# Storing and reloading the split queries and keys part by part

## The diff under test

Each part has a semaphore of its own for its store (e_pout becomes a list of three), and each store waits for its own part only. The loads are issued in the order in which their parts land, and query groups that hold the same part are filled by one transfer whose source is repeated (three, two and one groups, of 192, 128 and 64 KB). ScalarE and VectorE wait, before they overwrite a part, for the store of that part alone. The key transfers keep their sizes; the arithmetic is the same.

```diff
--- before.py
+++ after.py
@@ -250,7 +250,8 @@
         e_qkps, e_cos, e_qkrot, e_sin, e_qk = (event("e_qkps"), event("e_cos", 2, 0), event("e_qkrot", 1, 0),
                                                event("e_sin", 2, 0), event("e_qk"))
         e_split = event("e_split", 4)
-        e_pout, e_qs, e_ku = event("e_pout", 3, by=16), event("e_qs", 6, by=16), event("e_ku", 3, by=16)
+        e_pout = [event(f"e_pout{part}", by=16) for part in range(3)]
+        e_qs, e_ku = event("e_qs", 3, by=16), event("e_ku", 3, by=16)
         e_km = event("e_km", 2, 4)
         e_vps, e_v = event("e_vps"), event("e_v")
         e_amm, e_amax = event("e_amm", *AUNITS), event("e_amax", *AUNITS)
@@ -460,26 +461,39 @@
                         keep_x(i - 2)
                     if s1:
                         b, o = i + 2, (ph + 2) % 3
-                        wait(sp, e_split, L, b)
-                        wait(sp, e_qs, L, b - 3)
-                        wait(sp, e_ku, L, b - 3, own=w_sp)
-                        for part in range(3):
+                        def part_out(part):
+                            wait(sp, e_split, L, b, (1, 3, 4)[part])
                             sp.dma_start(parts_dram[o, :, part].rearrange("q p t -> p q t"),
                                          PARTS[:, part, :].rearrange("p (q t) -> p q t", q=2)
-                                         ).then_inc(e_pout.sem, 16)
-                        wait(sp, e_pout, L, b, own=w_sp)
-
-                        wait(sp, e_km, L, b - 1, own=w_sp)
-                        for t0, n in ((0, 3), (3, 2), (5, 1)):
+                                         ).then_inc(e_pout[part].sem, 16)
+
+                        def keys_in(t0, n):
                             src = parts_dram[o, 1, TERMS_K[t0]:TERMS_K[t0] + n]
                             sp.dma_start(KU[PAIR * t0:PAIR * (t0 + n), :, :].rearrange("p c t -> p (c t)"),
                                          src.rearrange("a (r c) t -> (a r) (c t)", c=NC8)).then_inc(e_ku.sem, 16)
+
+                        def queries_in(t0, n):
+                            src = parts_dram[o, 0, TERMS_Q[t0]].rearrange("(r c) t -> r (c t)", c=NC8)
+                            sp.dma_start(QS[PAIR * t0:PAIR * (t0 + n), o, :, :].rearrange("p c t -> p (c t)"),
+                                         src.unsqueeze(0).to_broadcast([n, PAIR, NC8 * T])).then_inc(e_qs.sem, 16)
+
+                        wait(sp, e_qs, L, b - 3)
+                        wait(sp, e_ku, L, b - 3, own=w_sp)
+                        part_out(0)
+                        part_out(1)
+                        wait(sp, e_pout[0], L, b, own=w_sp)
                         wait(sp, e_cmm, L, b - 3)
                         wait(sp, e_amm, L, b - 3, own=w_sp)
-                        for t in range(NT):
-                            sp.dma_start(QS[PAIR * t:PAIR * (t + 1), o, :, :].rearrange("p c t -> p (c t)"),
-                                         parts_dram[o, 0, TERMS_Q[t]].rearrange("(r c) t -> r (c t)", c=NC8)
-                                         ).then_inc(e_qs.sem, 16)
+                        wait(sp, e_km, L, b - 1, own=w_sp)
+                        queries_in(0, 3)
+                        keys_in(5, 1)
+                        part_out(2)
+                        wait(sp, e_pout[1], L, b, own=w_sp)
+                        queries_in(3, 2)
+                        keys_in(3, 2)
+                        wait(sp, e_pout[2], L, b, own=w_sp)
+                        keys_in(0, 3)
+                        queries_in(5, 1)
 
                 def load_gb(b):
 
@@ -667,7 +681,7 @@
                     if s1 and s == 4 - L:
 
                         wait(act, e_qk, L, i + 2)
-                        wait(act, e_pout, L, i + 1)
+                        wait(act, e_pout[0], L, i + 1)
                         nc.scalar.activation(PARTS[:, 0, :], QK[:, :], ACT.Copy).then_inc(e_split.sem, 1)
                     if s == 1 and L == 1 and (not isinstance(i, int) or i + 3 < NB):
                         weigh(i + 3)
@@ -681,6 +695,7 @@
                     if s1 and s == 5 - L:
 
                         wait(act, e_split, L, i + 2, 2)
+                        wait(act, e_pout[1], L, i + 1)
                         nc.scalar.activation(PARTS[:, 1, :], RES[:, :], ACT.Copy).then_inc(e_split.sem, 1)
                     if s2 and s == 9:
                         wait(act, e_nmT, L, i + 1)
@@ -1300,6 +1315,7 @@
                     if s1 and (s, k) == (5, 0 if L else 3):
 
                         wait(dve, e_split, L, i + 2, 3)
+                        wait(dve, e_pout[2], L, i + 1)
                         v.tensor_tensor(PARTS[:, 2, :], RES[:, :], PARTS[:, 1, :], ALU.subtract
                                         ).then_inc(e_split.sem, 1)
                     if s5 and (5, 2) <= (s, k) <= (8, 0):
```

## The computation

```python
h = layernorm(x) * (1 + ca) + sa
q, k, v = (h @ Wq.T + bq), (h @ Wk.T + bk), (h @ Wv.T + bv)     # 16 heads of 8
q, k = rope(q) * scale, rope(k)
dots = einsum("bnih,bnjh->bnij", q, k)                         # causal mask
o = einsum("bnij,bnjh->bnih", softmax(dots), v)
x = x + ga * (o @ Wo.T + bo)
x = x + gb * moe0(layernorm(x) * (1 + cb) + sb)                # top 2 of 8 experts
# layer 1: 32 half heads of 4 without rope, differential attention, then top 1 of 8 experts
```

## The kernel as it stood

| | before |
|---|---|
| median of three runs | 2490.38 us |
| profiled execution, and its span | 2482.36 us, 2480.4 us |
| PE, DVE, ACT, POOL busy | 78%, 69%, 55%, 54% |
| chain that ended last: PE, DVE, DMA, SPq | 36%, 18%, 14%, 7% |
| of it DMA QS<-parts_dram and DMA parts_dram<-PARTS | 2%, 3% |
| PE L820, first layer 0 product: idle before it | 78.2 us, 73.0 of them ended by DMA QS<-parts_dram |
| DVE L1327, masking of the keys: idle before it | 32.2 us, 32.0 of them ended by DMA KU<-parts_dram |
| QS<-parts_dram | 384 transfers of 64 KB, in both layers |

### One profiled run, no edit

How to read it: one execution, slowest core, us unless ns; L and a number is a source line. 1 busy time by engine, 2 the same in 40 slices (tenths; PEclk the granted TensorE clock), 3 DMA queues, 4 the chain that set the end, 5 groups by cost and what they waited for, 6 DMA issues and landing times.

```text
span 2480.4 us, 52415 instructions
## 1 busy us (share of the span) xinstructions
PE 1943.3 (78%) x16390; PEld 1247.7 (50%) x16391; DVE 1708.2 (69%) x4514; ACT 1356.6 (55%) x2969; POOL 1328.3 (54%) x1808
## 2 busy tenths in 40 slices
PE   3678778787877569996588888888888888888453
PEld 1455555555555359996244444444444444444232
DVE  3567777777777432221689999889999999997222
ACT  1245554455555334443377777777777777776311
POOL 1145555555555521112247777777767777665645
PEclk6799998889999879998599999999999999999766
DMA  6122322222222123442222222222222222221143
GB/s 188 50 75 67 84 83 65 81 70 84 66 83 80 48 92 123 121 127 76 51 56 75 80 71 69 74 76 79 68 69 78 75 79 64 60 70 44 49 146 115
DMA packets 172250, 199.26 MB, mean 80 GB/s; under 512 B 32158, under 2 KB 135918, under 8 KB 172016
## 3 DMA queue, kind: packets, MB, share of 16 engines
q1 hardware_dynamic: 157680, 165.87, 23.8%
q0 software_dynamic: 14336, 30.50, 4.0%
HBM read 120.11 MB, written 79.27 MB: 80 GB/s over the span
## 4 chain that ended last, share of the span: by engine, by line
PE 36%; DVE 18%; DMA 14%; issue 12%; ACT 7%; SPq 7%; POOL 6%; ACTq 0%; POOLq 0%; DVEq 0%
DVE MX L1345 8%; PE CS L838 5%; PE OB L855 5%; PE CS L1027 5%; PE AB L816 5%; PE AB L1015 4%; DMA max_dram<-MTS 3%; DMA QS<-max_dram 3%; SPq L480 3%; DMA parts_dram<-PARTS 3%; ACT PT L702 3%; DMA QS<-parts_dram 2%; PE AB L820 2%; SPq L475 2%; POOL QK L1638 2%
## 5 line engine op out<-in xcount | busy, mean ns | idle before, releaser
L1345 DVE TENSOR_REDUCE MX<-AB 128x2 f32<-128x512 f32 (+1 forms) x1408 | 925.5, 680 | 193.2 <-PE AB L816 90.9
L702 ACT ACTIVATE PT<-CS 128x512 f32<-128x512 f32 x1408 | 761.4, 603 | 175.1 <-PE CS L838 146.5
L838 PE MATMUL CS<-QS,KM 128*128 128x256 bf16 (+1 forms) x3072 | 528.9, 266 | 9.6 <-DMA QS<-max_dram 3.7
L816 PE MATMUL AB<-KM,QS 96*128 96x512 bf16 x1024 | 385.3, 393 | 52.6 <-DVE MX L1345 19.6
L855 PE MATMUL OB<-PT,VB 128*32 128x256 f32 (+1 forms) x6144 | 387.3, 369 | 0.0
L838 PEld LDWEIGHTS CS<-QS,KM 128*128 128x128 bf16 x3072 | 275.7, 100 | 176.3 <-ACT PT L702 45.1
L855 PEld LDWEIGHTS OB<-PT,VB 128*32 128x32 f32 x6144 | 165.7, 109 | 147.4 <-issue 68.7
L816 PEld LDWEIGHTS AB<-KM,QS 96*128 96x128 bf16 x1024 | 99.5, 97 | 188.6 <-DVE MX L1345 97.8
L1703 POOL DMA_INDIRECT xs<-H,SIDX x128 | 136.0, 1062 | 76.5 <-DVE SIDX L1438 43.2
L1648 POOL TENSOR_TENSOR RMS<-RMS,NHALF 128x32 f32<-128x32 f32 x32 | 174.5, 5452 | 2.7
L1505 DVE TENSOR_TENSOR OT<-CS,KM 128x256 f32<-128x256 f32 x71 | 30.1, 425 | 206.4 <-PE CS L1027 206.4
(11 more groups left out here) (265 smaller groups left out, 3655.6 us busy)
## 6 DMA issues: line engine op xcount, KB each, us to landing
parts_dram<-PARTS SPq DMA_DIRECT2D x192, 128.0 KB
QS<-parts_dram SPq DMA_DIRECT2D x384, 64.0 KB
MB<-mod_dram SPq DMA_DIRECT2D x64, 320.0 KB, 3.4
xs<-KM SPq DMA_DIRECT2D x32, 385.0 KB, 3.3
KU<-parts_dram SPq DMA_DIRECT2D x64, 192.0 KB
KM<-xs SPq DMA_DIRECT2D x71, 128.0 KB, 2.2
ys<-OT SPq DMA_DIRECT2D x71, 128.0 KB, 1.7
KU<-parts_dram SPq DMA_DIRECT2D x64, 128.0 KB
```

Of the source, the lines that this page charges most:

```text
L702: nc.scalar.activation(PT[:, (2 * G + kb) % 4, g0 * w:g1 * w], CS[n % 3][:, :], ACT.Exp).then_inc(e_exp.sem, 1)
L816: mm(bank[:, :].rearrange("p (j t) -> p j t", j=2), QS[0:ROWS, o, c, q * P:q * P + P], KM[0:ROWS, o, j:j + 2, c, :], start=True, stop=True ...
L838: x = mm(CS[n % 3][:, g * w:g * w + w], KM[:, o, j, c, kb * P:kb * P + P], QS[:, o, c, T - w:T], start=(g == 0), stop=bool(L), skip_group_ ...
L1345: v.tensor_reduce(dst, src, AX.X, ALU.max).then_inc(e_amax.sem, 1)
```

## Expected

Layer 0's chain of waits through the query rows was taken as the bound, masked keys close behind. 3 to 10 us over 32 steps plus 3 to 6 us from late rows made about 12 us: 2478 us, between 2464 and 2489.

## Timing with the edit

| | before | after |
|---|---|---|
| median | 2492.48 us (4 runs) | 2680.64 us (4 runs, 2673.78 to 2688.88) |
| profiled execution, and its span | 2482.36, 2480.4 us | 2688.88, 2687.1 us |

What follows compares the result with a forecast made beforehand.

Steps and rivals of the forecast that it cites:

- That the last query rows land 2 to 2.5 us earlier: Layer 0 step: last query rows land 2 to 2.5 us earlier, 1.3 us from halved issue, first stores no longer queueing.
- That 0.1 to 0.3 us per step are left before the masked keys take over: Layer 0, TensorE's first product: only 0.1 to 0.3 us gained per step before masked keys limit; 3 to 10 us over 32.
- That layer 1 counts for nothing: Layer 1: keys are masked earlier and no wait for these loads was found, so no gain was counted.
- The strongest way to the other side: Layer 0: loads share queues with third store, keys land later, VectorE waits about 0.5 us in 32 steps; 2505 us; slower 0.04.
- That a shorter stop may spare a little low clock: TensorE ahead of layer 0's first product: a shorter stop may spare a little low clock; no separate size given.

## Review

### Why the prediction was wrong

The changed kernel took 2680.64 us; 2478 us, between 2464 and 2489, had been predicted. In what follows a part is one of the three bf16 parts of the queries and keys, the third store is the store of the last of them, the masks are VectorE's masking of the keys, and the first product is the matmul with which TensorE opens a layer 0 step and which needs masks and query rows.

**Main cause.** The time went into the form of two of the three new query transfers, not into the new order. They read one part's 16 rows three or two times with the repetition as the outermost dimension of the source. With the new order kept and these replaced by single transfers of 64 KB, the kernel took 2460.9 us: the form costs 220 us, the order gives back 32 us (ratio to the kernel before 0.9857, 0.9833 to 0.9882).

**What is slow about them.** The number of copies seems to set how many DMA engines a transfer uses. The small packets point to it: there are 4800 fewer under 512 B (27358 against 32158), and 2 layers x 32 batches x (6 x 16 - (3 + 2 + 16)) = 4800 is what comes out if each transfer ends with one small packet on each engine, 16 for a single transfer, 3 for three copies and 2 for two. The kernels with only the three copies or only the two copies have 29278 and 30238, which the same count gives exactly. By this count there are 192 KB on 3 engines and 128 KB on 2, which is 64 KB on each engine, where a single transfer puts 4 KB on each of 16. The traces here do not name engines: the numbers of engines are an estimate from the packet counts, and which engines a transfer takes is not shown. Reading rows twice is not needed for the slowness: key transfers of 3 x 16 and 2 x 16 different rows, with nothing repeated and the queries single, made 2707.07 us.

**What it holds up.** The third store is issued behind the three-copy transfer and took 6.30 us in place of 2.00; the keys behind it waited, then the masks, then the first product. In the step looked at, the last query rows landed 11.62 us after VectorE had finished the third part, against 8.85 us in the kernel before. With only the three copies left the store took 6.27 us and the kernel 2641.35 us; with only the two copies, issued behind the store, the store took 2.25 us and the kernel 2584.52 us. In layer 0 of the changed kernel the masks waited 82.9 us in 32 waits for keys (20.2 us in 4 before), and in the step looked at the first product started 0.10 us after they ended. A second wait lies ahead of the masks in VectorE's order: 58.2 us in 27 waits for GpSimd's scatters, of which there were 0.2 us before. In the changed kernel the masks still had to wait for the keys after it, in 32 waits; with only the two copies the scatters were the longer wait, 62.4 us against 33.3 us for keys, and in the step looked at the only one.

**Step by step.**

- *That the last query rows land 2 to 2.5 us earlier, 1.3 us of it by three issues fewer.* This is the step that failed: they landed 2.8 us later (11.62 against 8.85 us after the third part was finished). I counted transfers, not how their rows are spread over engines. In the old order the three transfers saved 0.84 us of issue (1.85 us for three, 2.69 for six), yet the last rows took 6.95 us to land after their issue, not 2.27, and the kernel 2647.5 us.
- *That 0.1 to 0.3 us per step are left before the masked keys take over, about 12 us in all.* The mechanism held once the form was mended: with single transfers in the new order the first product started 0.10 us after the masks, having still stood 1.39 us. The 0.10 us is also the lower end that I read as a gain from the kernel before (666.56 to 666.66 us), so in such a step there was nothing to gain. Over layer 0 the stops ahead of the first product fell from 78.2 to 66.2 us, by 12.0 us. The kernel gained 32 us: its profiled execution is 19.5 us faster, with 16.8 us inside layer 0 (747.3 to 730.5 us) and 2.7 us at its start, and the other 13 us come from profiled executions that lie off their medians, the kernel before 11 us under, this one 2 us over. What makes up the difference beyond the 12.0 us of stops I have not separated.
- *That layer 1 counts for nothing.* Wrong: layer 1 grew by 84.5 us. Its keys had slack for a 2.00 us store, not for one of about 5.8 us followed by keys that take about 4 us. With the repeated transfers issued last, in the old order, layer 1 kept its length (1089.6 us against 1086.4).
- *The strongest way to the other side: the first loads share the queues with the third store, the key rows land later, VectorE waits 0.5 us more in each step of layer 0, 2505 us.* It named the path that suffered, from the third store to the keys and the masks, with the wrong reason and about a tenth of the size (15 us against 188): with 256 KB of ordinary loads ahead of it the store took 1.90 to 2.88 us, with one repeated load among them 6.27 us. The chance of 0.04 for slower was far too small for a change that also gave the query transfers a form which the kernel before does not use.
- *That a shorter stop may spare a little low clock.* The stops grew, and the clock moved the other way: between 400 and 830 us the mean granted clock fell from 0.92 to 0.86, where 1 is full speed. TensorE stood 181.5 us ahead of the first products of layer 0, against 78.2 us before.

```profile
400.00:830.00 430.00, 349.24 (x3176) 237.29 (x3176) 325.33 (x978) 220.87 (x482) 232.97 (x350) 0.92 0.27 74
```
```profile
400.00:830.00 430.00, 304.47 (x2728) 211.66 (x2766) 282.79 (x853) 194.27 (x424) 204.54 (x314) 0.86 0.23 65
```

These are the same stretch before and after: its bounds and length, the busy time of PE, PEld, DVE, ACT and POOL, then granted clock, DMA share and GB/s. The share of the DMA engines falls from 0.27 to 0.23 while the chain's share of DMA rises from 14% to 31%: the mean over 16 engines went down while a store on the chain took 6.30 us in place of 2.00.

### What to carry to other kernels

Before several transfers are merged into one, look at the outermost dimension of the source: a dimension of 2 or 3 can cost more than the issues saved, here 220 us over 64 batches, or 3.4 us in each, against 0.84 us of issue. The count of small packets on the page changes with it, and it can be worked out before the run: in all five kernels with narrow transfers it came out exactly as if each transfer ended with one small packet on each of its engines. Here the slow transfer also held up what was issued behind it in the same queue (a store of 6.27 us, against 2.25 us with the slow transfer issued after it), and scatters from another queue came late behind it too (58.2 us of waits, against 0.2), so the first that looks slow in the chain (here a store) need not be the one at fault.

### What the runs showed of the hardware that was not expected

- The same 384 KB of query rows, issued behind the stores and the keys, took 4.53 us from the first issue to the last landing as six single transfers (662.07 to 666.60 us in the kernel before) and 8.39 us as two repeated transfers and a single one (609.79 to 618.18 us in the old order): 85 KB per us against 46.
- The issue of a repeated transfer on SyncE takes 0.72 us (three copies, median of 64 in the kernel with only these) or 0.63 us (two copies, likewise), against 0.42 us for a single one (median of 384 in the kernel before): three issues fewer saved 0.84 us of 2.69, not half.
- GpSimd's scatters land late too, though they have another queue, when they go out after a narrow transfer. VectorE waited for them (POS) for 58.2 us in 27 waits in the changed kernel, and for 2.5 us in 3 waits with six single transfers in the new order. With narrow key transfers in place of narrow query transfers it was 1.6 us: the first of them is issued 0.8 us after the second scatter of a step (616.88 against 616.09 us), where the narrow query transfers are issued ahead of it (606.93 and 608.64 against 609.35 us in the changed kernel). The first two cases:

```profile
DVE POS L1443 <- DMA xs<-H,SIDX: 58.2, 27, 2.8
```
```profile
DVE POS L1444 <- DMA xs<-H,SIDX: 2.5, 3, 1.1
```
